# A vision-transformer tower on one core: two programs with a semaphore clear between them, made into one

### What does this kernel compute?

```python
x = patch_product(x) + patch_b                     # 16 x 16 patches -> D = 192
x = layernorm(x) * ln_g + ln_b + sinusoidal_pe
identity = x
x = gelu(x @ ff1_w + ff1_b) @ ff2_w + ff2_b        # F = 768, "ff1" in the kernel
x = sparse_attn(x) + identity                      # 12 heads, windows of 64, "at1"
x = x + gelu(x @ ff1_w + ff1_b) @ ff2_w + ff2_b    # the same weights again, "ff2"
h = layernorm(x + attention(x))                    # other weights, "at2"
# routed feed-forward ("ro" and "mo"): per image one of 3 experts by the mean of its tokens
scores = softmax(mean(h, axis=1) @ Wg.T); e = argmax(scores)
y = gelu(h @ W1[e] + b1[e]) @ W2[e] + b2[e]
out = layernorm(h + scores[e] * y)
```

### What was edited?

Both blocks become one, with no barrier. Stages of like kind (ff1 and ff2; at1 and at2; patch, routing and the routed feed-forward) share semaphores by name. GpSimd clears those of the patch stage and ff1 during at1's second tile, and those of at1 at the start of ff2. ff2's weights are loaded by SyncE behind at1's last placement, and split by ScalarE and VectorE behind three slots of at1's last tile; ff2's first product waits for at1's last low output. For this the buffers are laid out anew: `wl` of the feed-forward takes the place of `wraw`, and at1's `ks`, `vt` and `vr` move. The next attention's weights get a place of their own; ff1 loads them without its wait for the split, ff2 in its third tile. At the start of an attention GpSimd places `q` ahead of `k`, and the routed stage loads all four of SyncE's first images ahead of its first weights.

```diff
     def sem(self, name):
-        self.semaphores.append(self.nc.alloc_semaphore(f"{self.stage}_{name}"))
-        return self.semaphores[-1]
+        if name not in self.semaphores:
+            self.semaphores[name] = self.nc.alloc_semaphore(f"{self.stage}_{name}")
+        return self.semaphores[name]
...
     def load_weights(sp):
+        if before:
+            sp.wait_ge(cleared, 1)
+            before.operands_placed(sp)
         for f in range(NC):
             sp.dma_start(chunk(wraw, f), chunk(w_ff, f)).then_inc(s_w[f], 16)
 
     def weights_hi(act, f):
+        if f == 0 and before:
+            before.values_placed(act)
         act.wait_ge(s_w[f], 16)
         nc.scalar.copy(chunk(wh, f), chunk(wraw, f)).then_inc(s_wh, 1)
 
...
+            if before and isinstance(t, int) and t < 2:
+                before.input_read(sp, t)
             sp.dma_start(x[:, u].bitcast(F32), state_in[:, :, bass.ds(t * TILE, TILE)]).then_inc(s_ld[u], 16)
 
         if experts:
             load(0, 0)
-            load_weights(sp)
         sp.dma_start(bias[:], b_ff).then_inc(s_bias, 16)
         sp.dma_start(idraw[:], ident_d).then_inc(s_idl, 16)
...
                 sp.dma_start(blob2[:, W2C * e + 2 * NC * D:W2C * e + W2C], b2[e]).then_inc(s_eb, 16)
-        sp.wait_ge(s_wl, 2 * NC)
-        following.load(sp)
-
         def clear(k):
 
             w, at = spans[k]
@@ -474,6 +478,7 @@
             sp.dma_start(w[:, at:at + n], blank[:, 0:n]).then_inc(s_zero, 16)
 
         if operands:
+            following.load(sp)
...
+            if t == 2:
+                sp.wait_ge(cleared, 2)
+                following.load(sp)
...
         if experts:
+            pool.wait_ge(s_gl, 1)
+            pool.wait_ge(s_ld[1], 16)
+            clear(pool)
             nc.gpsimd.memset(el[0:1, 0:1].bitcast(F32), 0.0).then_inc(s_el, 1)
             pool.wait_ge(s_el, 1)
...
         nc.scalar.activation(warm[:], warm[:], ACT.Gelu_apprx_tanh)
-        if experts:
-            for f in range(NC):
-                weights_hi(act, f)
...
     def vector(dve, following):
-        if experts:
-            for f in range(NC):
-                weights_lo(dve, f)
...
                     pe.wait_ge(s_wl, 2 * f + 2)
+                if before and f == 0 and isinstance(t, int) and t == 0:
+                    before.out_read(pe)
                 product_fm(nc, hid[n % HB][:], w1(f), slice(0, P),
                            (x[:, u, 0], x[:, u, 1], x[:, u, 2])).then_inc(s_hid, 1)
...
         wh = m.sb("wh", [P, 2, WQ + WP], F32R)
-    m.at = W_HI
+    m.at = W_A
+    ks = m.sb("ks", [P, 3, 2, 2, 2 * P], F32R)
+    vt = m.sb("vt", [P, 2, 2, 3, D], BF16)
+    vr = m.sb("vr", [P, 2, 2, D], F32)
+    assert m.at <= G
+    m.at = G
     ee = m.sb("ee", [P, 2, SC], F32)
     eh = m.sb("eh", [P, 2, SC], F16)
     el = m.sb("el", [P, 2, SC], F16)
     et = m.sb("et", [P, 2, 2, SC], F16)
     res = m.sb("res", [P, 2, 3, TILE], F32R)
-    ks = m.sb("ks", [P, 3, 2, 2, 2 * P], F32R)
-    vt = m.sb("vt", [P, 2, 2, 3, D], BF16)
-    vr = m.sb("vr", [P, 2, 2, D], F32)
     mx = m.sb("mx", [P, NH], F32R)
     rs = m.sb("rs", [P, NH], F32)
...
+    def operands_placed(eng):
+        for j in range(3):
+            eng.wait_ge(s_pl[j], placed(NT - 1, j))
+
+    def input_read(eng, k):
+
+        eng.wait_ge(s_v, 2 * (NT - 1 + k))
+
+    def values_placed(eng):
+        eng.wait_ge(s_vpp, 4 * NT)
+
+    def out_read(eng):
+        eng.wait_ge(s_ol, 2 * NT)
+
...
             body(2 * i + 2, 0)
             body(2 * i + 3, 1)
         body(6, 0)
+        if following:
+            following.load(sp)
...
         pool.wait_ge(s_qkl, 3)
+        place_q(pool, 0, 2, 2, TOK, s_kp)
         place_k(pool, 0, 2, 2, 0, s_kp)
-        place_q(pool, 0, 2, 2, TOK, s_kp)
         if normed:
...
-        tiles(pool, lambda t, u: [slot(t, u, j) for j in range(BLK)], NT, 2)
+        def body(t, u):
+            for j in range(BLK):
+                slot(t, u, j)
+                if clear and j == 0 and isinstance(t, int) and t == 1:
+                    clear(pool)
+
+        tiles(pool, body, NT, 2)
         if not normed:
             slot(NT + 1, (NT + 1) % 2, 0)
 
-    def scalar(act):
+    def scalar(act, following=None):
...
-        tiles(act, lambda t, u: [slot(t, u, j) for j in range(BLK)], NT, 2)
+        def body(t, u):
+            for j in range(BLK):
+                slot(t, u, j)
+                if following and isinstance(t, int) and t == NT and j < following.parts // 2:
+                    following.hi(act, 2 * j)
+                    following.hi(act, 2 * j + 1)
+
+        tiles(act, body, NT, 2)
         if not normed:
             slot(NT + 1, (NT + 1) % 2, 0)
 
-    def vector(dve):
...
+        def body(t, u):
+            for j in range(BLK):
+                slot(t, u, j)
+                if following and isinstance(t, int) and t == NT and j < following.parts // 2:
+                    following.lo(dve, 2 * j)
+                    following.lo(dve, 2 * j + 1)
+
+        tiles(dve, body, NT, 2)
         if not normed:
             slot(NT + 1, (NT + 1) % 2, 0)
         if normed:
...
-        for s in range(GRP // 4):
+        for s in range(GRP // 2):
             load_image(sp, 0, 0, s)
         load1(0, 0)
-        for s in range(GRP // 4, GRP // 2):
-            load_image(sp, 0, 0, s)
         blocks(sp, body)
 
...
-    first_half, second_half = [], []
-    m = Memory(nc, "all", first_half)
+    cleared = nc.alloc_semaphore("cleared")
+    of_rows, of_ff, of_att = {}, {}, {}
...
 
-    def clear(semaphores):
-
-        nc.all_engine_barrier()
-        nc.clear_and_free_semaphores(semaphores)
-        nc.all_engine_barrier()
-
-    ff1, w_ff1, from_ff1 = ff_stage(nc, first_half, stored[1], stored[0], warm, "ff1", x0, y, ins["w_ff"], ins["b_ff"], ins["ident_ff"],
-                                    False, operands=operands)
-    patch = patch_stage(nc, first_half, stored[0], ins["patches"], ins["w_patch"], ins["rows"], idf, x0, w_ff1, warm)
-    at1, w_at1, _ = att_stage(nc, first_half, stored[2], placed[0], "at1", stored[1], stored[0], from_ff1, y, x0, ins["w_att1"],
-                              ins["c_att1"], (ins["ident"], idf), state_out=x2, operands=operands, warm=warm)
+    def clear(semaphores, pool):
+
+        numbers = [each.num for each in semaphores]
+        assert sorted(numbers) == list(range(min(numbers), max(numbers) + 1))
+        pool.sem_clear(range(min(numbers), max(numbers) + 1)).then_inc(cleared, 1)
+
+    ff1, w_ff1, from_ff1 = ff_stage(nc, of_ff, stored[1], stored[0], warm, "ff1", x0, y, ins["w_ff"], ins["b_ff"],
+                                    ins["ident_ff"], False, operands=operands)
+    patch = patch_stage(nc, of_rows, stored[0], ins["patches"], ins["w_patch"], ins["rows"], idf, x0, w_ff1, warm)
+    of_first = list(of_ff.values()) + list(of_rows.values())
+    at1, w_at1, from_at1 = att_stage(nc, of_att, stored[2], placed[0], "at1", stored[1], stored[0], from_ff1, y, x0,
+                                     ins["w_att1"], ins["c_att1"], (ins["ident"], idf), state_out=x2, operands=operands,
+                                     warm=warm, clear=lambda pool: clear(of_first, pool))
+    of_at1 = list(of_att.values())
+    ff2, w_ff2, from_ff2 = ff_stage(nc, of_ff, stored[3], stored[2][0:1], warm, "ff2", x2, x3, ins["w_ff"], ins["b_ff"],
+                                    ins["ident_ff"], True, experts=(ins["w_exp"], ins["b1_exp"], ins["b2_exp"], first, second),
+                                    before=from_at1, cleared=cleared, clear=lambda pool: clear(of_at1, pool))
+    at2, w_at2, from_at2 = att_stage(nc, of_att, stored[4], placed[1], "at2", stored[3], stored[3], from_ff2, x3, x3,
+                                     ins["w_att2"], ins["c_att2"], (ins["ident_tm"], idf), rows_d=ins["b_out2"],
+                                     sel_d=ins["sel"], hidden=h, means=means, operands=operands,
...
@@ -1881,72 +1937,46 @@
             patch.sync(sp)
             w_ff1.load(sp)
             ff1.sync(sp, w_at1)
-            at1.sync(sp)
+            at1.sync(sp, w_ff2)
+            ff2.sync(sp, w_at2)
+            at2.sync(sp)
+            route.sync(sp)
+            moe.sync(sp)
 
         @block.gpsimd
         def _(pool):
             patch.gpsimd(pool)
             ff1.gpsimd(pool)
             at1.gpsimd(pool)
+            ff2.gpsimd(pool)
+            at2.gpsimd(pool)
+            moe.gpsimd(pool)
 
...
+            ff2.scalar(act, w_at2)
...
-    clear(first_half)
-    ff2, _, from_ff2 = ff_stage(nc, second_half, stored[3], stored[2][0:1], warm, "ff2", x2, x3, ins["w_ff"], ins["b_ff"], ins["ident_ff"],
-                                True, experts=(ins["w_exp"], ins["b1_exp"], ins["b2_exp"], first, second))
...
-    with nc.Block() as block:
...
```

More of the change, by code:

```diff
@@ L51 @@
 X = OPERANDS + 93312
[L52 to L55, removed]
+W_ATT = X + 12288
+W_A = W_ATT + 12288
+W_B = W_A + 12288
+G = W_B + 12288
 OUT = G + 8192 + 2 * 12288
```

(71 more changed lines are left out.)

### What did one profiled run look like?

The page is one execution under the profiler, slowest core; times in us unless marked ns, Lnnn a source line. Parts: engine busy times, 40 slices in busy tenths (PEclk is TensorE's granted clock), DMA queues, the critical chain, the costliest instruction groups (busy, mean ns, idle before and its releaser), DMA issues.

```text
span 1023.8 us, 21951 instructions
## 1 busy us (share of the span) xinstructions
PE 876.8 (86%) x7066; PEld 761.6 (74%) x7066; DVE 694.3 (68%) x1624; ACT 557.8 (54%) x932; POOL 351.7 (34%) x379
## 2 busy tenths in 40 slices
PE   6997999958999998629999868999999618998992
PEld 6986888847888777518888657998998616887982
DVE  5999666634666666516787536888888624887885
ACT  4533344436888788524445356777777216555550
POOL 0112000044555556400332235666667400232331
PEclk9998999978999999869999979999999758999996
DMA  7583777374355554244766654355552026565651
GB/s 287 190 301 109 276 263 260 132 219 103 92 156 158 154 154 110 94 144 120 277 236 242 217 156 93 101 146 141 147 140 77 24 95 254 186 235 199 242 188 37
DMA packets 114478, 172.88 MB, mean 169 GB/s; under 512 B 61984, under 2 KB 72544, under 8 KB 109536
## 3 DMA queue, kind: packets, MB, share of 16 engines
q1 hardware_dynamic: 92256, 119.29, 37.1%
q0 software_dynamic: 10944, 32.52, 9.1%
q10 hardware_dynamic: 11200, 20.12, 6.4%
HBM read 94.21 MB, written 40.85 MB: 132 GB/s over the span
## 4 chain that ended last, share of the span: by engine, by line
PE 20%; issue 15%; POOL 5%; DVE 4%; DMA 4%; ACT 3%; SPq 2%; POOLq 2%; ACTq 1%; DVEq 0%
PE at_po L1291 2%; DMA ff_x<-x 2%; POOL out L1528 2%; SPq L825 2%; PE at_pt L1271 1%; POOLq L1516 1%; PE at_sc L1225 1%; POOL ff_el L519 1%; POOL mo_rstd L1586 1%; DMA all_kb<-at_ks 1%; PE at_sc L1234 1%; PE ff_hid L85 1%; PE at_sc L1227 1%; PE at_sc L1226 1%; DMA h<-at_out 1%
## 5 line engine op out<-in xcount | busy, mean ns | idle before, releaser
L948 POOL TENSOR_TENSOR at_el<-at_ee,at_eh 128x768 f16<-128x768 f32 x64 | 105.6, 1650 | 153.0 <-ACT at_vt L1002 79.5
L559 ACT ACTIVATE ff_g<-ff_hid,ff_bias 128x512 f32<-128x512 f32 x96 | 66.2, 690 | 111.0 <-PE ff_hid L89 111.0
L1123 DVE TENSOR_REDUCE at_mx<-at_sc 128x12 fp32r<-128x768 f32 x64 | 61.3, 957 | 39.7 <-PE at_sc L1227 38.2
L605 DVE CAST ff_gh<-ff_g 128x512 fp32r<-128x512 f32 x96 | 48.4, 504 | 57.7 <-ACT ff_g L559 57.5
L1291 PE MATMUL at_po<-all_vb,at_et 128*128 128x68 bf16 x1920 | 71.6, 195 | 14.2 <-DVE at_ot L1131 7.8
L1291 PEld LDWEIGHTS at_po<-all_vb,at_et 128*128 128x128 f16 x1920 | 64.7, 98 | 24.7 <-issue 22.1
L1225 PE MATMUL at_sc<-all_kb,all_q 128*128 128x256 f32 x192 | 61.0, 318 | 24.7 <-DMA all_kb<-at_ks 12.0
L607 DVE TENSOR_TENSOR ff_gl<-ff_g,ff_gh 128x512 fp32r<-128x512 f32 x96 | 79.6, 829 | 3.3
L929 POOL TENSOR_TENSOR all_vb<-at_vt,at_one 64x576 bf16<-64x576 bf16 x64 | 73.1, 1141 | 3.7 <-ACT at_vt L1002 1.2
L1622 ACT ACTIVATE mo_g<-mo_hid,mo_w 128x512 f32<-128x512 f32 x60 | 41.1, 685 | 58.7 <-PE mo_hid L89 49.7
L1036 ACT ACTIVATE at_ee<-at_sc 128x768 f32<-128x768 f32 x64 | 51.9, 811 | 34.9 <-PE at_sc L1234 34.6
(11 more groups left out here) (281 smaller groups left out, 2859.6 us busy)
## 6 DMA issues: line engine op xcount, KB each, us to landing
mo_w<-expert_first SPq DMA_DIRECT2D x10, 1539.0 KB, 6.4
mo_w<-expert_second SPq DMA_DIRECT2D x10, 1248.0 KB, 8.8
ff_x<-x SPq DMA_DIRECT2D x16, 768.0 KB, 6.4
all_q<-at_ks SPq DMA_DIRECT2D x92, 128.0 KB, 3.5
all_kb<-at_ks SPq DMA_DIRECT2D x348, 32.0 KB, 2.0
pe_raw<-patches SPq DMA_DIRECT2D x7, 1536.0 KB, 7.0
at_res<-x ACTq DMA_DIRECT2D x12, 768.0 KB, 8.2
x<-pe_out POOLq DMA_DIRECT2D x8, 768.0 KB, 3.9
```

The source lines that it names most:

```text
L559: nc.scalar.activation(g[:, n % HB], hid[n % HB][:], ACT.Gelu_apprx_tanh, bias=bias[:, f:f + 1]).then_inc(s_g, 1)
L948: nc.gpsimd.tensor_tensor(el[:, j % 2], ee[:, j % 2], eh[:, j % 2], ALU.subtract).then_inc(s_el, 1)
L1123: nc.vector.tensor_reduce(mx[:], s3, AX.X, ALU.max).then_inc(s_mx, 1)
```

### What were the times without the change?

| | before |
|---|---|
| times of 3 runs | 1025.65, 1026.01, 1031.66 us (median 1026.01) |
| the profiled execution | 1025.66 us, span 1023.8 us |
| TensorE busy, mean granted clock | 876.8 us (86%), 0.932 |
| VectorE / ScalarE / GpSimd busy | 694.3 / 557.8 / 351.7 us |
| TensorE busy from 425 to 445 us | 9.07 of 20 us |
| TensorE busy from 445 to 455 us | 0.00 of 10 us |
| DMA busy share from 455 to 470 us | 0.93 to 1.01 |

### What did the forecast say?

It took the seam to be bound by a serial hand-over, not TensorE or DMA bandwidth: 1026.0 - 15.1 (seam) + 0.5 (splits) - 1.2 (clock) - 1.5 (images) - 0.5 (q first) + 0.5 (semaphore clears) = 1008.7 us, between 1004 and 1014.

### Did it help?

Run time went down by 1.2%.

| | before | changed |
|---|---|---|
| times | 1025.65, 1026.01, 1031.66, 1028.7 us (median 1027.36) | 1016.94, 1014.0, 1017.92, 1013.4 us (median 1015.47) |
| ratio to before | | 0.9881, 95% interval 0.9848 to 0.9913 |
| profiled execution: time, span | 1025.66, 1023.8 us | 1016.94, 1015.3 us |
| mean granted clock | 0.932 | 0.937 |
| TensorE busy | 876.8 us | 877.1 us |

The kernel became 1.2% faster. The forecast was 1008.7 us with a range of 1004 to 1014, so the direction was met and the size was not: the measured median lies above the range.

The account below looks back on a forecast made before the run.

Parts of the forecast that it names:

- The seam's 15.1 us: Between first attention and second feed-forward: store, barriers, clear, weight load and split leave the path; first product at about 443.3, 15.1 us saved.
- half us for splits in the tail: First attention's tail: the six weight splits go between its slots, VectorE has less room in the first; 0.5 us added.
- the sum: Whole kernel: 1026.0 - 15.1 + 0.5 - 1.2 - 1.5 - 0.5 + 0.5 = 1008.7 us.
- a gain of 1.2 us for this stage: Second feed-forward's start: nine products at the slow clock cost up to 1.8 us; without the gap, 1.2 us is saved.
- The two small terms: Routed stage's image loads ahead of its weights, 1.5 us saved; q before k at attention's start, 0.5 us saved.
- the estimate of 1.5: Routed stage's start: four image loads go ahead of the 1.5 MB weight load, an estimated 1.5 us saved.
- The base: Whole kernel: the time before the change, 1026.0 us, from which the forecast's terms are taken.

### Why was the forecast right on the seam and too low on the time?

**Main cause of the outcome.** The gap between the first attention's last output and the second feed-forward's first product shrank from 15.27 to 0.15 us, and the kernel became 12 us faster (1027.4 to 1015.5 us). With the weights again loaded and split at the stage's start, but still no barrier, the gap was 4.2 us and the kernel took 1020.8 us. So 11.0 us of the seam come from the one program without barriers and clear, and 4.1 us from the early weights. Of the 11.0, 7.5 were the barriers' own stretch, and 3.5 a load and split that took less time without them (4.2 us against 7.7). Part of what the seam gave came back as new costs, above all in the second feed-forward.

**The seam's 15.1 us: right, to 0.1 us.** The forecast took VectorE's last step and the first product from the trace and said that nothing else would stand between them. Its half us for splits in the tail can't be judged: from the last score maximum to the last low output the first attention took 24.6 us before, 24.7 in the first profile of the changed kernel, 25.9 in the second, and 25.8 in the kernel that splits nothing there.

**What the sum left out: a queue.** This is the step that failed. The change moves the next attention's weight loads from the stage's start to its third tile (tile 2, counted from 0), and the forecast had no term for whom they would stand in front of there; it counted a gain of 1.2 us for this stage and no loss. SyncE issued them from 477.64 to 480.89 us, ahead of tile 3's input, which went out at 481.62 and came late: TensorE waited 3.4 us (4.3 in a second profile), then ran at a granted clock of 0.55 to 0.60 until 492. From tile 2's first product to tile 4's the stage took 29.3 us before and 34.0 and 34.8 after. With only these loads put behind the input that stretch took 30.6 us and the kernel 1008.7. Part of the kernel's gain lies in the second attention's tail, told of below: with TensorE kept busy in that tail in both kernels, the queue's place was worth 3.9 us (1011.7 to 1007.7), and 4.2 us in the stretch (34.7 to 30.6).

The Trainium skill says in "DMA: Bandwidth & Descriptors", under "Issuing engines are not separate DMA queues", that DMAs of several engines share the same 16 DMA engines, and that spreading them saves only the issuing sequencer's time, "which is usually small relative to the DMA itself". Here it was not small: the four issues took 3.3 us, half of the 6.5 us that the input behind them took to land, and they stood on the path. That loads in flight together share the DMA engines fits the trace: with the four loads placed close behind it the input took 8.1 us to land. Both came from SyncE; no run here issues them from another engine.

**What the sum could not see: the clock in a sparse tail.** In the second attention's tail TensorE has short steps with waits of 0.8 to 1.6 us between them, and the granted clock falls to 0.50 somewhere in it. In the kernel before it fell 12 us after the last score maximum and the tail took 23.5 us; in the changed kernel 7 and 7.6 us after, and 24.5 and 25.7 us. So only 1.0 to 2.2 us of the tail are new costs of the change. With the four loads behind tile 3's input, with k placed ahead of q, and with both, the clock fell 16.6 us after and the tail took 21.0 us each time, less than before the change: 30 products took 1.09 us there against 1.86 in the changed kernel. These 3.5 to 4.7 us are shared, which is why the two edits gave 6.8 and 6.0 us alone but only 7.9 together. Why the fall moves is open. In a kernel that differs from the changed one only behind this tail it fell after 12.9 us and the tail took 22.8, so it also moves between executions of the same work. With 16 unread products put into three of the waits the clock held and the tail took 20.5 us; the kernel's median was 1011.7, but by its ratio to the kernel before (0.9861 against 0.9881 and 0.9862) no gain of the whole kernel is shown.

**The clock at the stage's start: a gain that comes and goes.** The forecast counted 1.2 us because with the gap gone TensorE would come out of a busy stretch. In one profile of the changed kernel the first products did start 0.23 us apart and the first tile took 10.3 us (12.2 before); in the other the clock was 0.50 until about 451 us and the tile took 13.1, more than before. Of the six variants that start the stage right behind the attention, one took 10.3 us and five took 11.7 to 13.2. What comes ahead of the stage is not a busy stretch: TensorE was busy 9.07 of the 20 us from 425 to 445 before the change, and the clock went down in this tail in every profile. In the first profile it was back at 1.00 about 5 us before the tail's end; in the second it stayed at 0.50 from 431 us on.

The Trainium skill, in "TensorE: Matmul & The Clock Gate", under "What's actually happening", puts it as "the default state is throttled, and activity releases the throttle", and says that the number of slow products at a kernel's start differs from run to run of one kernel. At this stage's start the traces agree: one profile has no slow product there, the other about 14 (6.0 us at 0.425 us each). It also puts the cost of such a start at under 1% of a typical span; the 2.8 us between the two first tiles are 0.3% here.

**The two small terms.** Loading all four images first brought the routed stage's first transposes 4.0 us nearer, and then the first hidden product waited 4.3 us for the weights that had been put behind. By the stage's first rstd, counted from the first routing product, nothing was left in one profile (60.0 us against 59.9 before) and 3.3 us in the other. Six variants with the new order took 55.9 to 57.2 us, and the changed kernel with the old order put back 60.5, so the estimate of 1.5 was rather too small for this stretch; yet putting the old order back moved the kernel's time by only 0.6 us, within the spread. Placing q ahead of k was forecast as 0.5 us faster. The first attention's scores came 19.6 and 20.1 us after the stage's first product, against 17.0 before; with k first again it was 17.9. So this term had the wrong sign for the scores. But in other kernels with q first it was 17.5, so the order is not the whole cause, and what else sets it is open. Nor is it what made the first attention longer: to its last low output it took 235.5 us before, 238.8 and 237.7 after, and 238.4 with k first again; in all nine profiles of the one program it took 237.0 us or more. What costs these 1.6 us or more is open: the kernel that loads and splits the weights late still took 237.8, and no run puts back the buffers' old places or takes out the clear during the second tile.

**The base.** The forecast started from 1026.0, the median of three times. The kernel before had medians of 1026.4 to 1028.7 later. By the measured ratio of 0.9881 the changed kernel would stand at 1013.8 us against 1026.0, so 1.7 of the 6.8 us that the forecast missed by are the base. Of the other 5.1 us the queue's place explains about 4; the first attention, the tail and the lost gain at the stage's start, less what the routed stage gained, are of the size of the rest, but their spread of 2 to 3 us between profiles allows no closer sum.

### What carries over to other kernels?

Read a seam step by step: last step that must be over, first step that may start, and take the difference; here that was exact. Then follow every load that a change moves, also those that only make room, and ask which load of the same queue now stands behind it and how long before its data is needed. And where an engine's clock depends on what it did before, treat the clock in sparse tails (here 21.0 to 25.7 us for the same work) as a spread of some us on both sides, not as a term with a sign.

### What did the runs show of the hardware?

- In a tail of unchanged work the granted clock fell 7, 7.6, 12 to 13 or 16.6 us after the last score maximum, and the tail took 24.5, 25.7, 22.8 to 23.5 or 21.0 us. Three kernels with edits hundreds of microseconds ahead all had 16.6; but it also moved, from 7 to 12.9 us, where nothing ahead differed.
- Sixteen products that nothing reads, of 0.25 us each, placed in waits, kept the granted clock at 1.00 and shortened the tail by 4 to 5.2 us in the profile. A gain of the whole kernel is not shown.
- An idle time of 3.4 us cost more than itself: the clock was at 0.55 to 0.60 for the 4 us after it, in which 11 products ran where 18 fit.
- The first of six weight chunks landed 2.8 us after its issue when no input load went just ahead of it, and 5.6 us when one did (one profile of each).
